# Taps of an attention layer: input turned on the host, normalisation on GpSimd alone

### Which function is being tuned?

```python
def _layernorm(x, axis=-1, eps=1e-05):
    m = jnp.mean(x, axis=axis, keepdims=True)
    v = jnp.var(x, axis=axis, keepdims=True)
    return (x - m) / jnp.sqrt(v + eps)
def _L0_attn_ref(x, w_lin):                 # x is the normalised input
    w = jnp.einsum('btc,fc->btf', x, w_lin).reshape(B, T, H, K)   # H=16 heads, K=31 taps
    w = jax.nn.softmax(w.astype(jnp.float32), axis=-1).astype(x.dtype)
    ...                                     # row t of head h sums rows t-30..t of x, weighted by its 31 taps
    out = jnp.einsum('bhts,bhsr->bhtr', we, xh)
    return out.transpose(0, 2, 1, 3).reshape(B, T, C)
x = x + _layernorm(_L0_attn_ref(_layernorm(x, axis=-1), L0_attn_w_lin), axis=-1)
x = x + _layernorm(_L0_ffn_ref(_layernorm(x, axis=-1), ...), axis=-1)   # 16 experts, top 2, and a shared expert
```

### Which lines change?

The host hands over a second copy of x, turned so that channels lie on the partitions. TensorE no longer turns x. The taps are formed from raw x; the mean over the channels is taken out of the weights once, in the head, and the deviation is applied as the scale of the exponential. GpSimd computes the deviation, the low part of the turned input, and the normalised rows of both tiles of a pair (in place), which ACT did. The weights come in half as many bytes and are doubled on the chip. GpSimd's masks (`places`) are all made in the head, and the loads for the second half are issued early, in product step 3. The splitting of the shared expert's weights moves from the taps stage to the product stage and from GpSimd to VectorE.

```diff
+            def load_xf(n):
+                if n > 2:
+                    sp.wait_ge(s["psl_full"], n * 2)
+                sp.dma_start(xf[:, n % 3].rearrange("p u c -> p (u c)"), xf_d[n // NPR, n % NPR]).then_inc(s[f"xf_in{n % 3}"], 16)
...
+                if h == 0 and i == 3:
+                    for n in range(NPR, NPR + 3):
+                        load_xf(n)
+                    for n in range(NPR, NPR + 4):
+                        load_x(n)
...
+            def deviation(n):
+                r = rstd[:, n % 6]
                 po.wait_ge(s["mv_ok"], n * 2 + 2)
-                scales(n, n % 2, mv, rstd, shift, "", 0, 2)
+                if n > 5:
+                    po.wait_ge(s["exp_ok"], n * 2 - 10)
+                nc.gpsimd.tensor_tensor(r, mv[:, n % 2, :, 1], eps[:, 0:2], ALU.add).then_inc(s["dev_ok"], 1)
+                po.wait_ge(s["dev_ok"], n + 1)
+                nc.gpsimd.tensor_tensor(r, r, neg_half[:, 0:2], ALU.pow).then_inc(s["norm_ok"], 1)
...
+            def low(n):
+                po.wait_ge(s["xth_ok"], n + 1)
+                nc.gpsimd.tensor_tensor(xtl[:, n % 3].rearrange("p u c -> p (u c)"), xf[:, n % 3].rearrange("p u c -> p (u c)"),
+                                        xth[n % 2][:].rearrange("p u c -> p (u c)").bitcast(F32),
+                                        ALU.subtract).then_inc(s["xtl_ok"], 1)
+
+            def normal(n):
+                po.wait_ge(s["norm_ok"], n + 1)
+                for u in range(2):
+                    nc.gpsimd.tensor_scalar(xt[:, n % 4, u], xt[:, n % 4, u], mv[:, n % 2, u, 0:1], rstd[:, n % 6, u:u + 1],
+                                            ALU.subtract, ALU.mult).then_inc(s["xn_ok"], 1)
+
             def taps_step(h, i):
-                at(h, i + 3, scales1)
-                if h == 0:
-                    places(i)
...
+                if h == 0 and i == -4:
+                    low(0)
+                    deviation(0)
+                    low(1)
+                    normal(0)
+                    places()
+                if h == 1 or i > 0:
+                    at(h, i + 1, low)
+                if h == 1 or i > -2:
+                    at(h, i + 2, deviation)
+                    at(h, i + 2, normal)
...
-            def low(n):
-                ve.wait_ge(s["xth_ok"], n + 1)
-                nc.vector.tensor_tensor(xtl[:, n % 2].rearrange("p u c -> p (u c)"), psx_pair,
-                                        xth[:, n % 2].rearrange("p u c -> p (u c)").bitcast(F32),
-                                        ALU.subtract).then_inc(s["xtl_ok"], 2)
-
             def moments(n):
                 q = n % 2
-                ve.wait_ge(s[f"x_in{q}"], n // 2 * 16 + 16)
+                ve.wait_ge(s[f"x_in{n % 4}"], n // 4 * 16 + 16)
+                if n > 1:
+                    ve.wait_ge(s["xn_ok"], n * 2 - 2)
...
+            def weights_low(k):
+                ve.wait_ge(s["g_hi"], k + 1)
+                whole, high, rest = weight_piece(k)
+                nc.vector.tensor_tensor(rest, whole, high.bitcast(F32), ALU.subtract)
...
-            def normal(n):
-                q = n % 2
-                act.wait_ge(s["norm_ok"], n + 1)
...
-                for u in range(2):
-                    nc.scalar.activation(xn[:, q, u], xt[:, q, u], ACT.Identity,
-                                         scale=rstd[:, q, u:u + 1], bias=shift[:, q, u:u + 1]).then_inc(s["xn_ok"], 1)
...
             def exps(n):
                 act.wait_ge(s["sub_ok"], n * 2 + 6)
-                both = ew[:, n % 2].rearrange("p u g k r -> p (u g k r)")
-                nc.scalar.activation(both, both, ACT.Exp).then_inc(s["exp_ok"], 2)
+                act.wait_ge(s["norm_ok"], n + 1)
+                for u in range(2):
+                    one = ew[:, n % 2, u].rearrange("p g k r -> p (g k r)")
+                    nc.scalar.activation(one, one, ACT.Exp, scale=rstd[:, n % 6, u:u + 1]).then_inc(s["exp_ok"], 1)
...
-            def turn_x(n):
-                if n == NPR:
-                    pe.wait_ge(s["av_ok"], (NCH - 1) * 2 + 4)
-                for u in range(2):
-                    m = n * 2 + u
-                    pe.wait_ge(s["xn_ok"], m + 5)
-                    pe.wait_ge(s["xtl_ok"], n * 2 + 2)
-                    for c in range(CC):
-                        ins = nc.tensor.transpose(psx[u][:, c * P:(c + 1) * P], xn[:, n % 2, u, c * P:(c + 1) * P], ident[:])
-                    ins.then_inc(s["psx_full"], 1)
...
             def taps_step(h, i):
-                at(h, i + 1, turn_x)
+                at(h, i, lambda n: taps(n, 0))
                 at(h, i - 2, turn_e)
-                at(h, i, taps)
+                at(h, i, lambda n: taps(n, 1))
```

More of the change, by code:

```diff
@@ L66, in build_program @@
         logits = sb("logits", [P, NT, GW])
[L67 to L71, removed]
+        later = Area(ctx, nc, "later", 2496)
+        slots = later.put("slots", [P, NT, TOPK], U32, 0)
+        share = later.put("share", [P, NT, TOPK], F32, 512)
+        shgate = later.put("shgate", [P, NT], F32, 1024)
+        ids = later.put("ids", [P, NBK], U32, 1280)
+        block_expert = later.put("block_expert", [1, NBK + 12], I32, 1856)
         banks = ctx.enter_context(nc.psum_tensor("bank", [P, 8, 512], F32))
@@ L83, in build_program @@
         sh = Shared(nc, sems, split, turned, ynt_d, shgate, pb)
-        attention(nc, x, wd, gw, wsh, wdn, split, raw, rows, sems, turned, sh, xn_d, yn_d, ynt_d, x2_d, ident, ones, neg_half, eps, logits, top, banks, pb)
+        attention(nc, x, xf_d, wd, gw, wsh, wdn, split, raw, rows, sems, turned, sh, xn_d, yn_d, ynt_d, x2_d, ident, ones, neg_half, eps, logits, top, later, banks, pb)
         work = Area(ctx, nc, "work", 3 * 8192)
@@ L164, in skewed, with attention @@
         step(i, i % 2)
-def attention(nc, x, wd, gw, wsh, wdn, split, raw, rows, sems, turned, sh, xn_d, yn_d, ynt_d, x2_d, ident, ones, neg_half, eps, logits, top, banks, pb):
+def attention(nc, x, xf_d, wd, gw, wsh, wdn, split, raw, rows, sems, turned, sh, xn_d, yn_d, ynt_d, x2_d, ident, ones, neg_half, eps, logits, top, later, banks, pb):
     x_blk = x.rearrange("(h u) (b j) c -> h (u b) j c", h=HALVES, j=J)
@@ L177, in attention @@
         taps_low = Area(ctx, nc, "taps_low", 4 * CC * 2 * J * HEADS)
-        wraw = taps_low.put("wraw", [P, CC, 2 * J, HEADS], F32, 0)
         wl = taps_low.put("wl", [P, CC, 2 * J, HEADS], F32R, 0)
         wh = rows.put("wh", [P, CC, 2 * J, HEADS], F32R, 0)
[L181 to L184, removed]
+        xf = rows.put("xf", [P, 3, 2, C], F32, 8192)
+        xtl = rows.put("xtl", [P, 3, 2, C], F32R, 8192)
+        xt = rows.put("xt", [P, 4, 2, C], F32, 14336)
+        xth = rows.put("xth0", [P, 2, C], F32R, 22528), later.put("xth1", [P, 2, C], F32R, 0)
         st = sb("st", [P, 2, 2, 6])
         mv = sb("mv", [P, 2, 2, 2])
-        rstd = sb("rstd", [P, 2, 2])
-        shift = sb("shift", [P, 2, 2])
+        rstd = sb("rstd", [P, 6, 2])
         mx = sb("mx", [P, 2, 2, HEADS])
@@ L235, in flow @@
             for i in range(NCH - 3, NCH + 7):
+                if taps_first:
+                    taps_step(1, i - NCH - 1)
                 product_step(0, i)
-                taps_step(1, i - NCH - 1)
+                if not taps_first:
+                    taps_step(1, i - NCH - 1)
             for i in range(6, NPR):
@@ L244, in flow, with twice @@
                 product_step(1, i)
+        def twice(w, c):
+            return w[:, c].rearrange("p (d j) h -> p d (j h)", d=2)
         def at(h, i, f):
@@ L267, in load_xs @@
                 if n % NCH == 0:
-                    for k in range(2):
-                        wait_apart(sp, s["sp_passed"], s[f"xn_out{k}"], (n // NCH + 1) * (NPR * 16))
+                    for k in range(4):
+                        wait_apart(sp, s["sp_passed"], s[f"xn_out{k}"], (n // NCH + 1) * (NPR * 8))
                 sp.wait_ge(s["pso_full"], n + 1)
@@ L285, in taps_step @@
             def taps_step(h, i):
-                at(h, i + 4, load_x)
-                at(h, i + 2, store_xn)
+                if h == 0 and i == -4:
+                    for n in range(2):
+                        load_xf(n)
+                        load_x(n)
+                    load_x(2)
+                if i >= h:
+                    at(h, i + 2, load_xf)
+                    at(h, i + 3, load_x)
+                at(h, i + 1, store_xn)
                 if h == 0 and i == 0:
                     sp.dma_start(gws[:], gw).then_inc(s["gw_in"], 16)
-                    sp.wait_ge(s["zeros"], 2)
+                    sp.wait_ge(s["consts"], 3)
                     for a in range(BATCH):
@@ L315, in _, with places @@
             nc.gpsimd.memset(ident[:], 0.0).then_inc(s["consts"], 1)
-            po.wait_ge(s["zeros"], 2)
-            po.wait_ge(s["consts"], 3)
+            po.wait_ge(s["consts"], 6)
             nc.gpsimd.affine_select(out=ident[:], in_=ident[:], compare_op=ALU.not_equal, fill=1.0, base=0,
```

(139 more changed lines are left out.)

75 lines of the change are left out of this document (41 added, 34 removed).

### What did one profiled run look like?

The page is one execution under the profiler, slowest core; times in us unless marked ns, Lnnn a source line. Parts: engine busy times, 40 slices in busy tenths (PEclk is TensorE's granted clock), DMA queues, the critical chain, the costliest instruction groups (busy, mean ns, idle before and its releaser), DMA issues.

```text
span 1018.1 us, 26583 instructions
## 1 busy us (share of the span) xinstructions
PE 911.0 (89%) x9256; PEld 811.4 (80%) x9256; DVE 825.2 (81%) x2054; ACT 526.8 (52%) x1213; POOL 559.0 (55%) x812
## 2 busy tenths in 40 slices
PE   4997688899767867889999899999999999999995
PEld 3886577788656756778888799999999888888884
DVE  4997999789798967877775588888888679888888
ACT  4893345788234544444444555555555455555552
POOL 3551565622155440058775566666664488786774
PEclk9998898899878879999999999999999999999997
DMA  5632688743268741122230565565567646655654
GB/s 172 191 105 60 178 235 251 232 132 105 69 182 254 221 162 63 52 86 81 69 123 22 115 181 177 174 185 178 172 180 154 195 145 218 212 189 177 196 167 155
DMA packets 155809, 158.16 MB, mean 155 GB/s; under 512 B 52528, under 2 KB 135600, under 8 KB 155696
## 3 DMA queue, kind: packets, MB, share of 16 engines
q1 hardware_dynamic: 120240, 97.19, 31.4%
q0 software_dynamic: 13056, 35.67, 13.1%
q10 hardware_dynamic: 22400, 23.73, 7.5%
HBM read 91.90 MB, written 64.63 MB: 154 GB/s over the span
## 4 chain that ended last, share of the span: by engine, by line
PE 44%; DVE 12%; ACT 4%; issue 1%; DMA 1%; SPq 0%; DVEq 0%; POOL 0%; POOLq 0%; ACTq 0%
PE bank L782 14%; PE bank L1245 11%; PE bank L798 8%; PE bank L1261 5%; PE bank L1230 3%; DVE hf L762 2%; PE bank L1254 1%; PE bank L1131 1%; DVE cx L1491 1%; DVE cff L1443 1%; DVE cff L1448 1%; DVE hl L768 1%; DVE cst L1452 1%; ACT hh L745 1%; ACT cff L752 1%
## 5 line engine op out<-in xcount | busy, mean ns | idle before, releaser
L837 POOL DMA_INDIRECT xg<-yn_scratch,ids x144 | 138.1, 959 | 88.8 <-PE bank L1230 69.8
L1382 POOL DMA_INDIRECT cy<-expert_rows,slots x128 | 141.8, 1107 | 57.2 <-issue 37.0
L782 PE MATMUL bank<-yh,gh 128*128 128x512 f32 x352 | 141.4, 402 | 10.9 <-DVE hf L762 10.9
L782 PE MATMUL bank<-yh,gl 128*128 128x512 f32 x352 | 140.9, 400 | 0.0
L782 PE MATMUL bank<-yl,gh 128*128 128x512 f32 x352 | 140.0, 398 | 0.0
L745 ACT ACTIVATE hh<-hf 128x512 fp32r<-128x512 f32 x96 | 60.8, 633 | 148.0 <-DVE hf L762 148.0
L939 POOL TENSOR_SCALAR in_row<-col,row_f 128x128 fp32r<-128x128 bf16 x128 | 87.7, 701 | 79.1 <-DVE row_f L1053 50.1
L661 PE MATMUL bank<-xbd,am 128*32 128x80 f32 x4096 | 101.4, 263 | 26.4 <-issue 17.0
L661 PEld LDWEIGHTS bank<-xbd,am 128*32 128x32 f32 x4096 | 89.2, 127 | 35.2 <-issue 27.9
L798 PE MATMUL bank<-dh,hh 128*128 128x256 f32 x384 | 108.1, 287 | 2.7 <-DVE hh L768 2.4
L798 PE MATMUL bank<-dl,hh 128*128 128x256 f32 x384 | 106.0, 281 | 0.0
(11 more groups left out here) (185 smaller groups left out, 2617.4 us busy)
## 6 DMA issues: line engine op xcount, KB each, us to landing
expert_rows<-yo SPq DMA_DIRECT2D x144, 128.0 KB
xbd<-xn_scratch SPq DMA_DIRECT2D x128, 72.0 KB, 2.6
xt<-x SPq DMA_DIRECT2D x32, 256.0 KB, 2.9
xn_scratch<-xn SPq DMA_DIRECT2D x64, 128.0 KB, 2.8
xr<-x SPq DMA_DIRECT2D x32, 256.0 KB, 4.2
x_scratch<-x SPq DMA_DIRECT2D x32, 256.0 KB, 4.5
yn_scratch<-yn ACTq DMA_DIRECT2D x32, 256.0 KB, 2.9
ynt_scratch<-ynt ACTq DMA_DIRECT2D x32, 256.0 KB, 3.0
```

Source lines behind the costliest of these rows:

```text
L782: ins = self.nc.tensor.matmul(self.pb[2 * k + half][:], w[:, c, col:col + P], y[:, n % 2, c, :], start=(j == 0), stop=(j == 5))
L837: return nc.gpsimd.indirect_dma_start(out=to, out_offset=None, in_=yn_d.rearrange("n p c -> (n p) c"), in_offset=bass.IndirectOffsetOnAxis ...
L1382: nc.gpsimd.indirect_dma_start(out=y[:, r, t, j], out_offset=None, in_=yg_d, in_offset=bass.IndirectOffsetOnAxis(ap=slots[:, 2 * unit + t, ...
```

### How long did it take before?

| what | us |
|---|---|
| time, median of 3 runs (1016.27 to 1019.28) | 1016.43 |
| the profiled execution, and its span | 1019.79, 1018.1 |
| busy over the span: PE, DVE, ACT, POOL | 911.0, 825.2, 526.8, 559.0 |
| first taps matmul starts | 14.63 |
| last taps matmul of the first half starts | 82.43 |
| first product of the first half starts | 89.82 |
| first taps matmul of the second half starts | 188.16 |
| first product of the second half starts | 266.64 |
| window 30 to 45 us, busy: PE, DVE, ACT, POOL | 14.96, 14.00, 12.66, 5.96 |
| window 165 to 180 us, busy: PE, DVE, ACT, POOL | 11.19, 12.73, 8.87, 8.96 |
| window 240 to 255 us, busy: PE, DVE, ACT, POOL | 14.92, 13.23, 12.70, 3.05 |

### What was predicted before the run?

GpSimd was to replace TensorE as the taps stages' bound at about 4.5 us a pair: nothing won in the first half, about 5 us in the second, later stages unchanged, giving 1011.5 us, range 999 to 1027.

### Faster or slower?

Change in run time: +1.8%.

The changed kernel took 1035.35 us, median of 4 runs (1030.73 to 1037.34), beside 1016.36 us before: a ratio of 1.0182, with a 95% interval of 1.0162 to 1.0202. It is slower by 1.8%, about 19 us. The profiled execution spans 1035.6 us, where that of before spans 1018.1.

The account below looks back on a forecast made before the run.

Parts of the forecast that it names:

- TensorE and VectorE would go at about 3.7 us a pair: Taps stage: without 0.65 us of input turning on TensorE and VectorE's 0.68 us subtraction, a 4.36 us pair could take about 3.7.
- The head would be shorter: Head: the first taps, at 14.63 us before, should start at about 10 us.
- GpSimd becomes the bound: Taps stage: low part 1.29, deviation 1.19 and two normalisations of 1.0 us each need about 4.5 us a pair on GpSimd.
- The first half would win nothing and lose nothing: First taps stage: GpSimd, through head work at about 17 us, ends fifteen further pairs near 83 us; taps ended at 82.8.
- In the second half the early loads would let GpSimd start about two steps ahead: Second taps stage: 16 pairs and some 10 us of residual work from about 172 us end near 254 instead of 259.7.
- The splits of the expert weights would move to places with room: Expert weights: their splits leave ACT and GpSimd for places with room; no size given.
- The stages behind would stay as they are: Stages behind the taps: no change in their time.
- The other side, named beforehand: Normalisation 1.2 us or more: pair at least 4.9, first half 6 us later, kernel about 1024 us; chance of slower 0.33.

### Why was the prediction wrong?

The main cause of the measured outcome: the change put so much work on GpSimd in every pair of tiles that it took the place of TensorE as the bound of both taps stages. Deviation, two normalisations of 128x256 and the low part of 128x512 (the turned input less its high part) follow one another without a gap and take 4.73 us a pair, where TensorE took 4.36 us before. In the overlap of the halves, with the residual and the scales of the first half in the same program, a step takes up to 7.7 us, and three steps take 20.3 us in place of 15.1. With 16 of the 256 columns normalised and nothing else altered the kernel took 1000.96 us instead of 1035.35; with the low part put back on VectorE it took 1016.66 us, the time of the kernel before.

The prediction was 1011.5 us, in a range of 999 to 1027, with the likeliest outcome faster. Point by point:

- **TensorE and VectorE would go at about 3.7 us a pair once the turning of the input is gone. Right.** With little left to normalise a pair took 3.64 us.
- **The head would be shorter, the first taps at about 10 us. Nearly right.** They start at 11.40 us; before, at 14.63.
- **GpSimd becomes the bound. Right,** and this is the mechanism of the loss. The size was wrong: a normalisation was put at 1.0 us, halfway between the 0.75 us of an addition of two tiles of that shape and a value of 1.2 us, to which the nearest tensor_scalar (0.70 us for half as many elements) was said to scale. It took 1.22 us (median; mean 1.23). That the 1.2 us fits is partly luck: 0.70 us doubled is 1.40, and the fixed part that would make it 1.2 was not given. The rest of the pair was put too high, at 2.5 us where it took 2.3, which hid some of the error. A pair is 4.73 us, not 4.5, which is about 3.7 us a half.
- **The first half would win nothing and lose nothing: GpSimd would end near 83 us, where the taps end. Wrong by 8.3 us.** The first product started at 98.1 us instead of 89.8. GpSimd's last low part ended at 86.24 + 1.28 = 87.5 us, 4.5 us after the forecast; 3.7 of that is the size above, and 0.8 is a wait for VectorE. The rest is that the ends of two different engines were compared: GpSimd's last low part is not the end of the stage, as the matmuls that use it come behind. The last taps matmul started at 90.87 us, 3.4 us later.
- **In the second half the early loads would let GpSimd start about two steps ahead, from about 172 us, and win 5 us. Wrong; this step failed most.** Here x is loaded early, but GpSimd works in the order of its program, and the first deviation of the second half stands behind the residual and scales of the step before. It ran at 189.44 us. Less the 8.3 us by which the first half was late, that is 181, and not 172. The change even moved this work back: GpSimd made the scales three steps ahead of the taps before, starting at 177.09 us, and makes the deviation two steps ahead now. From 189.44 us on, the pairs and the first half's remaining work took GpSimd 85.8 us, not 82, up to the end of its last low part at 275.2 us, and the taps ended 3.7 us behind that, at 278.9. So the forecast of 254 us was short by 8.3 us for the first half, 9 for the start, 4 for the work and 4 for the matmuls behind it. Beside the kernel before, the second half's first product came 19.1 us late, 10.8 us of it on top of the first half's loss, and about 5 of these 10.8 arose in the first three steps of the overlap. With 16 columns normalised for four pairs of the overlap alone a step there fell from 7.7 to 6.1 us, and the kernel took 1030.13 us.
- **The splits of the expert weights would move to places with room. Wrong in part.** VectorE has room, but five of its seven subtractions for these splits fall on instructions of GpSimd, which has none. Small operations of GpSimd took 0.64 to 0.85 us in place of 0.20 beside four of them, and a pair of normalisations 2.95 us in place of 2.43 beside the fifth, about 2.7 us together. This is read from the trace of the changed kernel; no run takes the splits out.
- **The stages behind would stay as they are. Right.** The lag was 19.1 us at the second half's first product and 17.5 us at the end.
- **The other side, named beforehand: a normalisation of 1.2 us or more gives about 1024 us.** The condition came true and the side was right, but the price was too small, although its pair of 4.9 us was longer than the 4.73 measured: the two steps above, the ends that were compared and the start of the second half, were missing from it.

The Trainium skill warned of this engine. Its page "GPSIMD Engine Reference" says in its opening that the engine is the wrong choice for ordinary elementwise arithmetic, and in section 4.1 that work with one input is roughly at line rate. The runs agree with the first sentence: the low part of a pair took 1.28 us on GpSimd and 0.68 us on VectorE. They do not agree with the second: 128x256 of a subtraction and a multiplication with one input tile took 1.22 us here, while ACT did the same shape in 0.59 us, and each further column cost GpSimd 3.3 ns, beside 2.0 ns for its operations with two input tiles (0.755 us for 256 columns, 1.277 for 512). The measurement decides.

Putting the normalisation of both tiles back on ACT gave 1019.93 us where ACT's program takes it one step later than GpSimd makes its scale, and 1034.33 us where both stand in the same step. The second is a loss of its own kind: ACT waits 5.4 us for GpSimd, then GpSimd 4.0 us for ACT, in turn, with both far from full. What stays open is how much of the remaining 2.6 us between 1019.93 and the kernel before's 1017.29 (ratio 1.0022, interval 0.9997 to 1.0048) is real.

### What carries over to other kernels?

When work is moved to an idle engine, add up its new pair of tiles in full, with every small operation and the wait between dependent ones, and compare it with the pair of the engine that bounds now; do this again for each stretch where two stages share that engine. Price an operation by the nearest row of the same instruction, scaled up, and not by a cheaper neighbour; where the part that does not grow with the size is unknown, carry both ends of the price through the sum. Look also at what the engine that is now the bound shares with its neighbours. An early load helps only where the program of the engine that uses it comes to it early, and two engines that hand work back and forth need their handovers in different steps.

### What did the runs show of the hardware that was not expected?

GpSimd's tensor_scalar with two operations in float32 over 128 partitions took 0.43 us for 16 columns, 0.80 us for 128 and 1.22 us for 256 (medians of 64, 64 and 64). That fits a fixed 0.38 us and 3.3 us per thousand columns ((1.22 - 0.43) / 240).

In the kernel with the low part on VectorE, the pair of normalisations took longer although nothing of it had changed. Its timeline:

```profile
50.57 2.94 POOL L412 TENSOR_SCALAR xt<-xt,mv,rstd 128x256 f32<-128x256 f32 x2
...
51.74 0.68 DVE L451 TENSOR_TENSOR xtl<-xf,xth 128x512 fp32r<-128x512 f32 x1
```

Two of them took 2.94 us, not 2.43, and VectorE's subtraction of two tiles in SBUF, 0.68 us long, lies across the start of the second. In the trace one of each such two lasts up to 1.74 us. The additional 0.5 us is close to the 0.6 us or so that remained of VectorE's instruction. The changed kernel shows the same beside VectorE's splits of the expert weights:

```profile
209.03 0.92 DVE L509 TENSOR_TENSOR gl<-graw,gh 128x704 fp32r<-128x704 f32 x1
...
209.16 0.85 POOL L377 TENSOR_TENSOR shift<-zero,mv 128x2 f32<-128x2 f32 x1
```

The small operation of GpSimd, elsewhere 0.20 us long, ended at 210.01 us, just after VectorE's subtraction at 209.95.

The Trainium skill, "SBUF — State Buffer", section "SBUF: two separate sides", says that GpSimd and a VectorE instruction with two SBUF inputs share one pair of ports, which the one that starts first holds for its whole instruction. By that rule the second normalisation stood until the subtraction was done; the trace agrees, with 2.94 beside 2.43 us.
